# A two-layer interaction kernel: weights of the triples packed into 14 slots a half instead of 16, with another order of the pairs

## The diff under test

A half has one slot for triples inside it and 13 for its pairs with each field of the other half, where it had 3 and 13. The 13 fields are cut into groups A (4), B (5) and E (4, whose first is X). The rows of the pairs are ordered so that the first 32 (squares and pairs inside a group) fit beside every other-half slot, at rows 96 to 127, and strips of 29 rows for each field of E fill the one slot of its own. So `pack` is one copy of 32 rows by 13 fields and 4 copies of 29 rows by one field, where it was one of 28 rows by 7 fields and 6 of one field. The pair products follow the groups. The joins write straight into w12t, on terms that ScalarE has copied there during the making of F (`start_own`); the copies from own_w (`place_own`) are gone. The masks of block 1 are made by two operations that stand after the turns of fields 12 and 13. Four fields a block instead of two are put into diag by VectorE (`DIRECT`). The columns of F and the rows of the inputs are reordered to match.

```diff
+A, B, E = range(0, 4), range(4, 9), range(9, HALF)
+X, LATER = E[0], E[1:]
+OTHERS = range(0, X)
+SEGMENTS = [[(B, 4)], [(A, 3), (A, 1)], [(B, 3), (B, 1)], [(A, 2), (B, 2)]]
+SEG = len(SEGMENTS)
+INSIDE = HALF
+IN_E = INSIDE + SEG * SEG
+FIRST = IN_E + tri(len(LATER) - 1)
+A_B = FIRST
+E_AB = A_B + len(A) * len(B)
+SECOND = E_AB + len(OTHERS)
+X_E = E_AB + len(E) * len(OTHERS)
+assert FIRST == ROWS_MAX and SECOND - FIRST <= ROWS_MAX and X_E + len(LATER) == NP
...
-    OWN = [9, 11, 12]
-    N_OWN = len(OWN)
-    SHORT = 7
-    MOVES = [(7, 0, 32, N_OWN + 7, ALONE), (7, 32, tri(8), N_OWN + 8, ALONE),
-             (10, 0, 32, N_OWN + 9, ALONE), (10, 32, 64, N_OWN + 10, ALONE), (10, 64, tri(11), N_OWN + 11, ALONE),
-             (8, 0, tri(9), 0, 64)]
     PACKS = 5
-    MOVED = 16 * (1 + len(MOVES))
+    MOVED = 16 * 2
+    MOVED2 = 16 * (len(E) - 1)
     ASIDE = 16 * (QUARTERS + 1)
-    PER_CHUNK = N_OWN + HALF
+    PER_CHUNK = 1 + HALF
     N_SLOTS = NCH * PER_CHUNK
     def slot_of(c, s):
         return c * PER_CHUNK + s
     def l_of(c, s):
-        return HALF * c + OWN[s] if s < N_OWN else HALF * (1 - c) + s - N_OWN
+        return HALF * c if s == 0 else HALF * (1 - c) + s - 1
     def rows_of(s):
-        ends = [row + end - first for _, first, end, slot, row in MOVES if slot == s]
-        if N_OWN <= s < N_OWN + SHORT:
-            ends = [ALONE + tri(SHORT)]
-        return max(ends + [tri(OWN[s] + 1) if s < N_OWN else NP + 1])
-    STAY = [s for s in range(PER_CHUNK) if rows_of(s) < ALONE]
-    MOVE = [s for s in range(PER_CHUNK) if rows_of(s) >= ALONE]
-    DIRECT = range(24, NF)
+        return ROWS * (len(E) - 1) + SECOND - FIRST if s == 0 else P
+    DIRECT = range(22, NF)
     PARTS = [[(N_PICK, 15), (0, 7), (15, 22), (7, N_PICK), (22, NF)]]
-    PARTS += [[(0, HALF), (HALF, 20), (20, 24)]] * (BLOCKS - 1)
-    LAG = 6
+    PARTS += [[(0, HALF), (HALF, 18), (18, 22)]] * (BLOCKS - 1)
...
-            for move in MOVES:
-                sp.dma_start(moved_to(0, move), moved_from(0, move)).then_inc(s_moved, 16)
+            sp.dma_start(first_to(0), first_from(0)).then_inc(s_moved, 16)
+            for k in range(1, len(E)):
+                sp.dma_start(second_to(0, k), second_from(0, k)).then_inc(s_moved2, 16)
+            sp.wait_ge(s_moved, 16)
+            sp.dma_start(second_to(0, 0), second_from(0, 0)).then_inc(s_moved, 16)
...
+            def start_own(c):
+                act.wait_ge(s_set, 2)
+                act.wait_ge(s_F, HALF * (c + 1))
+                fields = (1, 0, HALF)
+                for row, column, n in ((0, 0, HALF), (IN_E, COL_IN_E, FIRST - IN_E)):
+                    nc.scalar.copy(own_at(c, 0, row, fields, (0, 1, n)), own_pair(c, 0, column, fields, (0, 1, n)))
+                nc.scalar.copy(own_at(c, 0, INSIDE, fields, (0, SEG, SEG), (0, 1, SEG)),
+                               own_pair(c, 0, COL_E + len(B), fields, (0, STEP, SEG), (0, 1, SEG)))
+                nc.scalar.copy(second_at(c, 0, E_AB, (0, 1, len(A))),
+                               own_pair(c, X, COL_A + len(B), (0, STEP, len(A))))
+                nc.scalar.copy(second_at(c, 0, E_AB + len(A), (0, 1, len(B))),
+                               own_pair(c, X, COL_E, (0, 1, len(B)))).then_inc(s_start, 1)
...
+                if c == HALF + 1:
+                    start_own(0)
...
+            start_own(1)
+            start_cross(0)
+            start_cross(1)
...
-                    if b == 0 and n == GROUPS + GROUPS // 2 - 1:
-                        place_own(1)
-            def place_own(c):
-                act.wait_ge(s_set, 2)
-                act.wait_ge(s_own, c + 1)
...
-            def multiply(b, f):
-                c, j = divmod(f, HALF)
-                f0 = HALF * c
-                dve.wait_ge(s_turned, turned_by(b, f0, f + 1))
-                last = nc.vector.tensor_tensor(pairs[c][:, :, tri(j):tri(j + 1)], embT[b % 2][:, :, f0:f + 1],
-                                               embT[b % 2][:, :, f:f + 1].to_broadcast([P, ROWS, j + 1]), ALU.mult)
-                if j == HALF - 1:
-                    last.then_inc(s_pairs, 1)
+            def rows_at(c, row, n):
+                return pairs[c][:, :, row:row + n]
+            def emb_at(b, c, fields):
+                dve.wait_ge(s_turned, turned_by(b, HALF * c + fields[0], HALF * c + fields[-1] + 1))
+                return embT[b % 2][:, :, HALF * c + fields[0]:HALF * c + fields[-1] + 1]
+            def square(b, c):
+                fields = emb_at(b, c, range(HALF))
+                return nc.vector.tensor_tensor(rows_at(c, 0, HALF), fields, fields, ALU.mult)
...
+            def inside_a(b, c):
+                for j in range(1, len(A)):
+                    inside(b, c, A, j)
+            def inside_b(b, c, first=1, end=len(B)):
+                for j in range(first, end):
+                    inside(b, c, B, j)
+            def a_beside_b(b, c):
+                for i in (0, 2):
+                    out = rows_at(c, A_B + len(B) * i, 2 * len(B)).rearrange("p r (i j) -> p r i j", i=2)
+                    nc.vector.tensor_tensor(
+                        out, emb_at(b, c, A[i:i + 2]).unsqueeze(3).to_broadcast([P, ROWS, 2, len(B)]),
+                        emb_at(b, c, B).unsqueeze(2).to_broadcast([P, ROWS, 2, len(B)]), ALU.mult)
+                    breathe()
+            def e_beside_others(b, c, k):
+                beside(b, c, E[k], OTHERS, E_AB + len(OTHERS) * k)
+                breathe()
+            def inside_e(b, c):
+                beside(b, c, X, LATER, X_E)
+                for j in range(1, len(LATER)):
+                    last = inside(b, c, LATER, j, IN_E + tri(j - 1))
+                last.then_inc(s_pairs, 1)
+            def rest(b, c):
+                square(b, c)
+                breathe()
+                a_beside_b(b, c)
+                for k in range(len(E)):
+                    e_beside_others(b, c, k)
+                inside_e(b, c)
...
-            def pack(b, c):
+            def pack_first(b, c):
                 dve.wait_ge(s_T, NG * b + GROUPS * (c + 1))
-                nc.vector.tensor_copy(short_to(c), short_from(c)).then_inc(s_packed, 1)
-                if c == 1 and b == 0:
+                nc.vector.tensor_copy(first_to(c), first_from(c)).then_inc(s_packed, 1)
+            def pack_second(b, c):
+                if c == 0:
+                    dve.wait_ge(s_packed, packed_by(b, 1))
+                elif b == 0:
                     dve.wait_ge(s_aside, ASIDE)
-                if c == 1 and b > 0:
-                    dve.wait_ge(s_packed, packed_by(b, 3))
-                for move in MOVES:
-                    last = nc.vector.tensor_copy(moved_to(c, move), moved_from(c, move))
+                    dve.wait_ge(s_packed, packed_by(b, 1))
+                else:
+                    dve.wait_ge(s_packed, packed_by(b, 4))
+                for k in range(len(E)):
+                    last = nc.vector.tensor_copy(second_to(c, k), second_from(c, k))
                 last.then_inc(s_packed, 1)
...
-            def own_two(c, first, end):
-                for j in range(first, end):
-                    pairs_j = slice(tri(j), tri(j) + j + 1)
-                    last = nc.vector.tensor_copy(own_w[:, j, pairs_j], F_own(c, j, j, slice(0, j + 1)))
-                    if j + 1 < HALF:
-                        second = F_own(c, j, slice(j + 1, HALF), slice(0, j + 1))
-                        last = nc.vector.tensor_tensor(own_w[:, j + 1:HALF, pairs_j],
-                                                       F_own(c, slice(j + 1, HALF), j, slice(0, j + 1)),
-                                                       second if c == 0 else second.rearrange(swap), ALU.add)
-                return last
...
+                plus(own_at(c, B[0], A[0], beyond_A, (0, 1, nA)),
+                     own_pair(c, A[0], COL_A, (0, 1, nB + nE), (1, STEP, nA)))
+                plus(own_at(c, A[0], B[0], *beside_B, (0, 1, nB)),
+                     own_pair(c, B[0], COL_A, (0, nA * STEP, 2), (0, STEP, nA), (1, 1, nB)))
...
+                def one_turn(turn):
+                    for j in range(1, nA):
+                        to = own_at(c, B[0], row_inside(A, j)[0], beyond_A, (0, 1, j))
+                        if turn == 0:
+                            plus(to, own_pair(c, A[j], COL_A, (0, 1, nB + nE), (0, STEP, j)))
+                        else:
+                            plus(to, own_pair(c, A[0], COL_A + STEP * j, (0, 1, nB + nE), (1, 0, j)))
...
+                    to = second_at(c, 0, A_B, (1, 0, nE), (0, nB, nA), (0, 1, nB))
+                    in_A = second_at(c, 1, E_AB, (1, 0, nL), (0, 1, nA))
+                    in_B = second_at(c, 1, E_AB + nA, (1, 0, nL), (0, 1, nB))
+                    if turn == 0:
+                        add(to, own_pair(c, E[0], COL_A, (1, 0, nE), (0, STEP, nA), (0, 1, nB)),
+                            own_pair(c, B[0], COL_A + nB, (0, 1, nE), (0, STEP, nA), (1, 0, nB)))
```

(230 more changed lines are left out.)

143 lines of the change are left out of this document (98 added, 45 removed).

## The program it belongs to

```python
e = jnp.stack([tbl_f[ids[:, f]] for f in range(26)], axis=1)      # 512 x 26 x 32, f32
x1 = jnp.einsum('bik,bjk,hij->bhk', e, e, W1) + b1[None, :, None]   # 128 rows h
x2 = jnp.einsum('bik,bjk,hij->bhk', x1, e, W2) + b2[None, :, None]
z = jnp.sum(jnp.concatenate([x1, x2], axis=1), axis=-1)            # 512 x 256
h = jnp.concatenate([z, dense_ctx], axis=1)
h = jnp.maximum(h @ W_top1 + b_top1, 0.0)
h = jnp.maximum(h @ W_top2 + b_top2, 0.0)
y = h @ W_top3
```

## Where the time went without the edit

| what | value |
|---|---|
| median of 3 runs | 151.28 us (150.77 to 151.74) |
| profiled execution, its own time / its span | 151.26 us / 149.4 us |
| PE busy | 137.7 us (92%) |
| DVE busy | 106.3 us (71%) |
| ACT busy | 99.3 us (66%) |
| POOL busy | 85.6 us (57%) |
| chain that ended last | PE 54%, DVE 25%, issue 8%, DMA 6%, ACT 4% |

### Its profile

How to read it: one execution, slowest core, us unless ns; L and a number is a source line. 1 busy time by engine, 2 the same in 40 slices (tenths; PEclk the granted TensorE clock), 3 DMA queues, 4 the chain that set the end, 5 groups by cost and what they waited for, 6 DMA issues and landing times.

```text
span 149.4 us, 3288 instructions
## 1 busy us (share of the span) xinstructions
PE 137.7 (92%) x1162; PEld 125.9 (84%) x1162; DVE 106.3 (71%) x550; ACT 99.3 (66%) x210; POOL 85.6 (57%) x93
## 2 busy tenths in 40 slices
PE   0996999998899599999999999999999999999994
PEld 0964886966799498898999999899999989999992
DVE  7576999999999999997099999109999800408000
ACT  7643588999968986647667856766796576660032
POOL 4777767777777777777777787777775000000000
DMA  0999991000121111000010101010010000000000
GB/s 13 327 272 406 359 278 48 13 13 13 19 41 33 24 28 17 13 13 10 17 13 13 18 15 13 13 18 13 9 20 13 0 0 4 0 0 0 4 0 0
DMA packets 5484, 7.94 MB, mean 53 GB/s; under 512 B 2056, under 2 KB 3840, under 8 KB 5340
## 3 DMA queue, kind: packets, MB, share of 16 engines
q1 hardware_dynamic: 2716, 6.32, 13.1%
q0 software_dynamic: 2752, 1.41, 6.2%
HBM read 7.46 MB, written 0.00 MB: 50 GB/s over the span
## 4 chain that ended last, share of the span: by engine, by line
PE 54%; DVE 25%; issue 8%; DMA 6%; ACT 4%; POOL 2%; DVEq 0%
PE ring L808 25%; PE z_ps L826 17%; PE h_ps L875 6%; DMA emb<-in_tbl,idx 4%; DVE embT L547 4%; ACT diag L367 3%; DVE pairs L561 2%; DVE w12t L641 2%; DVE kept L528 2%; POOL emb L347 2%; DVE own_w L599 2%; DVE own_w L611 2%; DVE kept L532 1%; DVE hot L516 1%; DVE own_w L602 1%
## 5 line engine op out<-in xcount | busy, mean ns | idle before, releaser
L347 POOL DMA_INDIRECT emb<-in_tbl,idx x86 | 84.8, 986 | 28.0 <-issue 25.3
L808 PEld LDWEIGHTS ring<-diag,pairs 128*96 128x96 f32 (+1 forms) x512 | 48.7, 169 | 4.1 <-issue 1.9
L808 PE MATMUL ring<-diag,pairs 128*96 128x108 f32 (+1 forms) x512 | 50.1, 259 | 2.1 <-ACT diag L367 0.9
L561 DVE TENSOR_TENSOR pairs<-embT 128x32 f32<-128x32 f32 (+12 forms) x104 | 35.5, 381 | 11.4 <-PE ring L808 10.9
L394 ACT COPY room_t<-ring 96x432 f32<-96x432 f32 (+1 forms) x64 | 32.3, 516 | 14.5 <-PE ring L808 14.5
L367 ACT COPY diag<-embT 32x128 f32<-32x128 f32 (+2 forms) x56 | 33.7, 602 | 1.8 <-DVE embT L547 1.2
L826 PE MATMUL z_ps<-room_t,w 124*128 124x128 f32 (+7 forms) x256 | 30.7, 277 | 0.8 <-ACT w L440 0.7
L826 PEld LDWEIGHTS z_ps<-room_t,w 124*128 124x128 f32 (+7 forms) x256 | 29.3, 191 | 1.7 <-ACT w L440 0.9
L547 DVE STREAM_TRANSPOSE embT<-emb 128x32 f32<-128x32 f32 x104 | 17.5, 216 | 2.2 <-DMA emb<-in_tbl,idx 2.1
L796 PE MATMUL ring<-w1f,room_t 128*128 128x352 f32 x52 | 16.3, 462 | 1.7 <-DMA room_t<-in_w 1.7
L374 ACT COPY F<-ring 128x352 f32<-128x352 f32 x26 | 11.1, 456 | 8.6 <-PE ring L796 6.7
(11 more groups left out here) (72 smaller groups left out, 120.0 us busy)
## 6 DMA issues: line engine op xcount, KB each, us to landing
room_t<-in_w SPq DMA_DIRECT2D x6, 256.0 KB, 10.6
emb<-in_tbl,idx POOLq DMA_INDIRECT x86, 2.4
top<-in_top SPq DMA_DIRECT2D x1, 1026.5 KB
w<-in_small SPq DMA_DIRECT2D x1, 896.0 KB, 8.2
w<-in_small SPq DMA_DIRECT2D x1, 640.0 KB, 10.6
wz_nat<-in_wz SPq DMA_DIRECT2D x1, 640.0 KB, 11.5
F<-in_next SPq DMA_DIRECT2D x1, 448.0 KB, 9.3
w_nat<-in_w SPq DMA_DIRECT2D x1, 352.0 KB, 2.9
```

The costliest lines, as they stand in the source:

```text
L347: nc.gpsimd.indirect_dma_start(emb[b % 2][:, f, :], None, tables[f], bass.IndirectOffsetOnAxis(ap=idx[:, b, f:f + 1], axis=0)).then_inc(s_ ...
L561: last = nc.vector.tensor_tensor(pairs[c][:, :, tri(j):tri(j + 1)], embT[b % 2][:, :, f0:f + 1], embT[b % 2][:, :, f:f + 1].to_broadcast([ ...
L808: last = nc.tensor.matmul(sums_ps(n)[0:ROWS_OF[c], i * WIDE:(i + 1) * WIDE], pairs[c][:, r, :], diag[:, r, :, :], start=True, stop=True)
```

## Expected

The prediction took VectorE to set the pace up to 60.92 us and TensorE from the second block on. From 151.3 us it took 2.3 saved in later blocks and added 0.8 lost in the first part: near 149.9 us, range 148.0 to 151.7.

## Timing with the edit

The edit cost 2.9% of the run time.

The changed kernel takes 155.59 us (median of 4 runs, 154.86 to 156.16), the kernel before 151.03 us beside it: a ratio of 1.029, 95% interval 1.023 to 1.036. The forecast was 149.9 us.

The account below looks back on a forecast made before the run.

Parts of the forecast that it names:

- Four slots fewer save 0.92 us a block: Weighing in the three later blocks: four slots fewer at 0.23 us each, 2.75 us in all, directly on the path.
- VectorE's last direct turn slips by 1.3 us a block: Later blocks: two more fields put into diag end at 93.5 us, when sums want to begin; 0.4 us off, 2.3 saved.
- The first part loses 0.8 us: Stretch before the later blocks, paced by VectorE: joins, masks, products, direct fields, copies and slots together cost about 0.8 us.
- the direct fields of block 1: First part, VectorE: two more fields of block 1 put straight into diag add 1.8 us.
- the packing: First part: large copy grows from 0.63 to 1.1 us, but thirteen slots wait for it alone: 1.0 us back.
- Fourteen slots for thirteen: First part, TensorE: fourteen slots follow the large copy instead of thirteen (3.17 us), another 0.2 us.
- The joins: First part, VectorE: about as many operations of like sizes, ScalarE doing the rest; a gain of only 0.5 us.
- The masks in the gaps save 0.4 us, the products cost 0.6: First part, VectorE: masks fill gaps, some 0.4 us saved; 17 products a half for 13 cost about 0.6 us.
- The strongest rival named in the forecast: All blocks: diag gates the sums by 1 us each, new joins cost 2 us; about 152.9 us; slower by over 1%: 0.11.

## Looking back

### Why the prediction was wrong

The main cause of the 4.6 us by which the kernel became slower is VectorE's work on diag: four fields a block put there by VectorE (the direct fields) instead of two. With only that undone the changed kernel took 152.04 us instead of 155.59, 3.55 us less; a part of this is TensorE's clock, which fell to half while it waited for that work. No run added the two fields to the kernel before. Undoing in addition the order of two copies in the packing (the 13 lone rows of single fields first, then the large copy) gave 151.15 us, ratio 1.000 (0.997 to 1.004) to the kernel before. So the rest of the change (slots, order of the pairs, joins, masks, order of requests) is together neither a gain nor a loss as it stands: the joins begin 2.0 us late in that trace, and the shorter weighings pay for it.

In the traced runs the forecast of the span is off by about 6.5 us: 2.4 us for the late start of the joins, 2.0 us for VectorE's hold on the two later blocks, 1.6 us for TensorE's half clock, 0.5 us for the joins themselves. Step by step:

- *Four slots fewer save 0.92 us a block.* Right on TensorE, where the two halves of a weighing fell by 0.90 us. It reached the end only in the last block (28.71 to 27.81 us). In the two before, the block got 0.36 and 0.20 us longer.

- *VectorE's last direct turn slips by 1.3 us a block, which costs 0.4 us over all.* This step failed. Measured from the start of the block's weighing, the last direct turn (a field transposed straight into diag) ended after 12.9 us (87.1 to 100.1) where it had ended after 10.4 us (81.8 to 92.2): 2.5 us of slip, not 1.3. The two more fields are about 1.8 us of that; the rest is that the packing began 0.75 us after its input was there, because VectorE was still at products. The packing itself took 4.0 us as before. I had computed 93.5 us for a need at 93.5 us and called a tie a small loss. With a slip twice as long the sums waited 1.00 and 0.99 us instead of 0.29 and 0.27, and some 0.5 and 0.4 us more went to the wait for the lone rows, now copied behind the large copy, and to a slower matmul behind it. The loss was 0.36 + 0.90 and 0.20 + 0.90, 2.4 us in all, not 0.4. Even with two direct fields a block stayed at 26.25 us, and with the lone rows put first it took 25.84 us, so the order of VectorE's copies holds a part of it; the busy share of 71% hid that.

- *The first part loses 0.8 us.* It lost 5.34. Two terms were right: the direct fields of block 1 (+1.8 forecast, +1.93 measured) and the packing (-1.0, -1.01). Fourteen slots for thirteen (+0.2) cost next to nothing at full clock: 3.20 us from the weighing's start to the next matmul's with the idle stretches filled, 3.17 before. The terms as forecast add up to 0.7, not 0.8, which changes nothing. The joins were to give 0.5 us and gave 0.04: 38 operations for 37 and 27 for 26 cost the same, whatever ScalarE took over.

- *Nothing in the forecast for TensorE's clock.* The forecast left out that TensorE, idle 1.71 us and again 1.65 us while it waited for VectorE, would fall from its 2.4 GHz level to 1.2 GHz: the granted clock was 0.64 over the 4.8 us of the first block's last weighing, which took 4.99 us instead of 3.36. With the idle stretches filled by matmuls whose results are not used, and VectorE's work left as it was, the clock stayed at 1.00, the weighing took 3.36 us and the kernel 153.88 us, 1.7 us less. The Trainium skill, in TensorE: Matmul & The Clock Gate, section "Part 1: The HAM clock gate", says that the array runs at one of these two clocks depending on how busy it has lately been; the traces agree: whole microseconds at 0.50 granted and others at 1.00, such as 60 to 61 and 62 to 63 us of the changed kernel. This 1.7 us and the 3.55 us of the direct fields overlap, since with two direct fields TensorE did not wait before that weighing in the traced run and had its full clock there.

- *The masks in the gaps save 0.4 us, the products cost 0.6.* This is the larger failed step of the first part: the joins began 2.61 us late instead of 0.2. Two things that the forecast put at nothing come in here. Requesting the table rows later made TensorE's picks (its look-ups in the small tables) run at half clock and VectorE's first choice among the looked-up rows come at 17.53 instead of 16.30 us; but with that order undone the kernel took 155.5 us, because VectorE then waited 1.87 us for a gather. And since a product of a group needs all its fields, 48 of 182 rows of products moved behind the gathers; the same postponement cost the kernel before nothing (151.32 us, ratio 1.000). By the traces the stretch from the third choice to the joins took 10.40 us with the change, 7.66 before and 9.84 with the products only postponed, so about 0.6 us is more and smaller products and 2.2 us postponed ones. The postponed ones seem to count only because VectorE stood idle ahead of them (waits of 4.3 us before the first choice, against 2.1). This split is read from traces; no run took the late start of the joins away, and its cause stays open.

The range failed with it. The strongest rival named in the forecast, VectorE gating the sums by 1 us in every block and 2 us more for the new joins, gave 152.9 us. Its first half was of the right kind (0.7 us more in each of two blocks), its second did not come (the joins took as long as before), and it lacked the late start of the joins and the clock.

### What to carry to other kernels

When work is taken off the engine that is busy 92% of the time, look for the latest release that each other engine gives it, block by block: a saving is worth only the slack there, and a tie between two estimates should be counted as a loss. Work added to an engine that is busy 71% is not free if it stands between two waits of the other. Where a change makes TensorE wait in its busy part, price the matmuls behind the wait at half clock too: waits of 1.65 and 1.71 us cost it the full clock here, waits of 1.00 us before a later block's sums did not.

### What the runs showed of the hardware

TensorE's clock can fall after idle time of only 1.7 us: in the changed kernel it was 0.73 and then 0.50 in the microseconds after 58, behind an idle stretch of 1.71 us, while the kernel before idled 1.73 us from 10.96 to 12.69 us and kept 1.00. With two direct fields and the lone rows put aside first it kept 1.00 behind an idle stretch of 1.83 us. The length of a gap alone does not say whether it falls. The changed kernel's clock, in the columns of the four stretches above, and the gap in the kernel before:

```profile
58.00:59.00 1.00, 0.70 (x4) 0.70 (x5) 1.00 (x12) 0.00 (x0) 0.70 (x2) 0.73 0.00 0
59.00:60.00 1.00, 1.00 (x7) 0.78 (x5) 0.96 (x7) 0.59 (x1) 0.69 (x2) 0.50 0.13 16
...
12.69 1.45 PE L796 MATMUL ring<-w1f,room_t 128*128 128x352 f32 x4 [1.73 <-DMA room_t<-in_w]
```

A direct transpose of 32 partitions by 32 elements took 217 ns and one of 128 partitions by 32 took 207 ns in the changed kernel. So the four quarter transposes that put one field into diag cost 0.91 us, more than four times what one instruction over the same elements took. The Trainium skill's VectorE: DVE Perf Modes, section "The TRN2 errata", says that an operation reading from SBUF pays a fixed extra latency per instruction. The trace agrees in that the time goes by the instruction and not by the partitions, but it does not measure that latency by itself:

```profile
L632 DVE STREAM_TRANSPOSE diag<-emb 32x32 f32<-32x32 f32 x48 | 10.4, 217 | 0.5
L626 DVE STREAM_TRANSPOSE embT<-emb 128x32 f32<-128x32 f32 x104 | 14.3, 207 | 2.5 <-DMA emb<-in_tbl,idx 2.4
```
